# A decoder kernel: one expert sum instead of two, stores ahead of low parts, and the residual's tokens and bias added by transfers

**Profile.** One profiled execution on the slowest core, in us unless ns is written; L12 is line 12 of the kernel. 1 busy time (PEld: TensorE's weight loads), 2 busy tenths in 40 slices (PEclk: granted clock), 3 DMA queues, 4 the chain that ended last, 5 costly groups with the idle time before them and its releaser, 6 DMA issues. The chain is left out here.

```text
span 2081.6 us, 32781 instructions
## 1 busy us (share of the span) xinstructions
PE 1597.3 (77%) x10699; PEld 1020.5 (49%) x10700; DVE 1205.7 (58%) x2875; ACT 804.3 (39%) x1600; POOL 680.9 (33%) x819
## 2 busy tenths in 40 slices
PE   3169878686998776869977778799875924999992
PEld 2024357534343664344446643443573424888882
DVE  7167565444883754367737443776543473877783
ACT  3026642232465333415644233166432542333331
POOL 6000043433000453410005434000321063877774
PEclk9669999888899998969999889699997957999996
DMA  3920010753000135520010544100305241434346
GB/s 135 149 25 2 2 47 16 166 85 104 1 2 4 52 53 137 89 83 2 2 42 15 98 119 90 55 2 2 105 15 122 92 121 31 65 64 65 62 66 111
DMA packets 99409, 129.89 MB, mean 62 GB/s; under 512 B 37252, under 2 KB 80412, under 8 KB 97332
## 3 DMA queue, kind: packets, MB, share of 16 engines
q1 hardware_dynamic: 69844, 69.45, 15.2%
q0 software_dynamic: 29424, 58.64, 14.2%
HBM read 85.77 MB, written 49.93 MB: 65 GB/s over the span
## 5 line engine op out<-in xcount | busy, mean ns | idle before, releaser
L1053 ACT ACTIVATE probs<-psa 128x512 f32<-128x512 f32 (+3 forms) x928 | 427.8, 516 | 471.1 <-PE psa L1383 282.2
L1180 DVE TENSOR_REDUCE negp<-psd 128x1 f32<-128x512 f32 (+3 forms) x768 | 384.7, 552 | 177.7 <-PE psd L1374 145.7
L1372 PE MATMUL psd<-ks,qs 96*128 96x512 bf16 (+3 forms) x768 | 268.3, 364 | 82.7 <-PEq L401 60.7
L1380 PE MATMUL psa<-qs,ks 98*128 98x512 bf16 (+3 forms) x768 | 251.9, 343 | 20.3 <-DMA qs<-mrow 14.0
L1321 PE MATMUL psv<-probs,v 128*32 128x512 f32 (+4 forms) x2048 | 235.7, 535 | 0.0
L879 POOL CAST mpiece<-negp 128x16 bf16<-128x16 f32 (+1 forms) x48 | 9.7, 202 | 644.4 <-DVE negp L1165 340.6
L1372 PEld LDWEIGHTS psd<-ks,qs 96*128 96x128 bf16 x768 | 77.2, 101 | 255.5 <-DVE negp L1180 135.7
L1185 DVE TENSOR_REDUCE negp<-psd 128x2 f32<-128x308 f32 x256 | 112.8, 474 | 121.4 <-PE psd L1472 119.1
L1380 PEld LDWEIGHTS psa<-qs,ks 98*128 98x128 bf16 x768 | 75.8, 100 | 91.8 <-ACT probs L1053 35.4
L1374 PE MATMUL psd<-hide_q,identb 128*128 128x128 bf16 x512 | 120.7, 239 | 0.0
L471 ACT CAST actT_hi<-psd 128x512 fp32r<-128x512 f32 x96 | 52.9, 588 | 156.9 <-PE psd L465 156.7
(11 more groups left out here) (280 smaller groups left out, 3969.2 us busy)
## 6 DMA issues: line engine op xcount, KB each, us to landing
qs<-xq_pieces SPq DMA_DIRECT2D x96, 128.0 KB, 6.7
qk_pieces<-piece POOLq DMA_DIRECT2D x24, 384.0 KB, 3.6
ks<-qk_pieces POOLq DMA_DIRECT2D x36, 256.0 KB, 4.8
qs<-qk_pieces POOLq DMA_DIRECT2D x144, 64.0 KB, 2.8
w_raw<-w SPq DMA_DIRECT2D x16, 512.0 KB, 4.5
xq_pieces<-piece POOLq DMA_DIRECT2D x16, 384.0 KB, 6.0
moe_second_sum<-moe_tokens SPq DMA_DIRECT2D x33, 128.0 KB, 2.6
y<-x SPq DMA_DIRECT2D x4, 1024.0 KB, 7.9
```

The costliest lines, as they stand in the source:

```text
L1053: nc.scalar.activation(probs[:, n % PR, off:], psa[:, n % NA, off:], ACT.Exp, scale=D ** -0.5).then_inc(exp_done, 1)
L1180: nc.vector.tensor_reduce(negp[:, slot_, a // CH, at:at + 1], psd[:, u % ND, 0:b - a], AX.X, ALU.max, negate=True).then_inc(d_free, 1)
L1372: last = nc.tensor.matmul(bank[:, 0:bnd - a], qs[0:KS, i // TPC, h, i % TPC * P:(i % TPC + 1) * P], ks[0:KS, h, a:bnd], start=True, stop=n ...
L1380: last = nc.tensor.matmul(bank[:, off:], ks[0:KSM, h, j * P:(j + 1) * P], qs[0:KSM, c, h, off:], start=True, stop=not diag)
```

**Starting point.**

| | us |
|---|---|
| median of 3 runs (lowest to highest) | 2085.3 (2080.62 to 2088.29) |
| the profiled execution: time, span | 2083.36, 2081.6 |
| busy in the span: TensorE, VectorE, ScalarE, GpSimd | 1597.3, 1205.7, 804.3, 680.9 |
| first and last start of the add of `xr` (L978), four of them, median each | 296.6 and 1501.1, 4.632 |
| end of the expert weights' low parts on VectorE, start of the first table fetch | 1718.79, 1728.86 |
| start of the first transposes, of the first low part and of the first matmuls of the expert loop | 1741.40, 1742.51, 1743.08 |
| starts of three gathers near the end of the loop | 2039.37, 2043.56, 2047.48 |
| starts of the last two adds of the loop | 2049.52, 2051.61 |
| landing of the last add after its issue | 3.57 |

**Task.**

```python
h = _layernorm(x)                                # batch, 1024 tokens, 256 channels
a = h + attention(layernorm(h))                  # 16 heads, causal
m = a + new_gelu(layernorm(a) @ w_fc.T + b_fc) @ w_mlp_proj.T + b_mlp_proj
x = x + m
x = x + cross_attention(ctx, layernorm(x))       # 154 keys, masked
xt = layernorm(x)
ew, ei = top_k(xt @ gate_w, 2); ew = softmax(ew) # two experts of eight for each token
o = gelu(xt @ w1[e] + b1[e]) @ w2[e] + b2[e]
y = layernorm(xt + o) * ln_g[e] + ln_b[e]
x = x + sum over the two experts of ew * y
```

**Modification.** The second sum `moe_second_sum`, its clearing and the eight joining transfers are gone; every block adds into `out`. Since two blocks of different experts can hold the same token, the block map gets a third row, a count for the semaphore of the add one block back: it asks for that add only where a block is the first of an expert (or beyond the last block in use, or among the first three), and otherwise for the one two earlier, which has landed already. GpSimd reads this count with a register load in every block. The slot stores now come before the first eight low parts, the other eight come behind the barrier, on VectorE, and GpSimd makes none; table fetches and first gathers also come behind the barrier. In each batch `xr` is loaded during self-attention into other memory, gets the bias there from GpSimd, is stored to DRAM, and is added to `res` by two transfers with addition, of 512 KB each.

```diff
+ADD_AFTER = sum(e[0] == "st" for e in SELF[:SELF.index(("pieces", UNITS[-2]))]) + 1
...
-    xr, hid, rest2, piece2, ctx_s = overlay(r_at, ("xr", [P, NT, C], F32), ("hid", [P, 3, CH], F32), ("rest2", [P, KC, S2], F32),
+    hid, rest2, piece2, ctx_s = overlay(r_at + NT * C * 4, ("hid", [P, 3, CH], F32), ("rest2", [P, KC, S2], F32),
                                             ("piece2", [P, 3, KC, S2], BF16), ("ctx_s", [P, KC, S2W], F32))
     v = place("v", [P, NT, VW], F32)
-    un = place("un", [P, 2, CH], F32, at=act_at)
+    un, xr = overlay(act_at, ("un", [P, 2, CH], F32), ("xr", [P, NT, C], F32))
...
-                if not more:
-                    for n in range(N // P + 1):
-                        sp.dma_start(acc_dram[n * P:(n + 1) * P, :], y_dram[N:N + P, :]).then_inc(acc_clear, 16)
-
+                    if row == UNITS[-3]:
+                        load_x(sp, xr, b, xr_in)
                 sp.wait_ge(sum_done, N_SUM)
-                load_x(sp, xr, b, xr_in)
                 if more:
                     load_x(sp, y0, b + 1, x_in)
...
-                maximum_pieces(pool, SELF, 0)
+                def tokens_and_bias(n):
+
+                    if n == ADD_AFTER:
+                        pool.wait_ge(xr_in, 16)
+                        nc.gpsimd.tensor_tensor(xr[:], xr[:], bml_s[:].unsqueeze(1).to_broadcast([P, NT, C]), ALU.add).then_inc(xb_ready, 1)
+                        pool.wait_ge(xb_ready, 1)
+                        pool.dma_start(xb_dram, xr[:]).then_inc(xb_out, 16)
+
+                maximum_pieces(pool, SELF, 0, tokens_and_bias)
                 for c in range(NCH):
                     inverse_deviation(pool, NORMS["y2", c], 1e-10, c)
+                pool.wait_ge(xb_out, (b + 1) * 16)
+                pool.sem_inc(xb_passed, 1)
+                for c in range(NCH):
+                    part = slice(c * TPC, (c + 1) * TPC)
+                    pool.wait_ge(ln_done, NORMS["y2", c] + 1)
+                    pool.dma_start(res[:, part, :], xb_dram[:, part, :], accum_op=ALU.add, max_dma_last_dim=4096).then_inc(xa_in, 16)
                 scatter(range(NT // 2))
 
-                pool.wait_ge(ln_done, NORMS["y2", NCH - 1] + 1)
-                pool.wait_ge(xr_in, 16)
-                pool_once(pool, nc.gpsimd.tensor_tensor(res[:], res[:], xr[:], ALU.add))
-                nc.gpsimd.tensor_tensor(res[:], res[:], bml_s[:].unsqueeze(1).to_broadcast([P, NT, C]), ALU.add).then_inc(xa_ready, 1)
-                pool.wait_ge(xa_ready, 1)
                 for k in range(KC):
                     piece_three(pool, k, piece2[:, 2, k], rest2[:, k], piece2[:, 1, k], xk_p2, xk_pieces)
...
-                if not more:
-                    for e in range(EARLY_LOW):
-                        pool.wait_ge(expert_high, e + 1)
-                        nc.gpsimd.tensor_tensor(expert_lo[0][:, e, :], expert_raw[0][:, e, :], expert_hi[0][:, e, :].bitcast(F32),
-                                                ALU.subtract).then_inc(expert_low, 1)
-                    pool.wait_ge(expert_low, EARLY_LOW)
...
+                act.wait_ge(xb_out, (b + 1) * 16)
...
-                if not more:
-                    expert_highs(range(0, E // 2))
                 for c in range(NCH):
                     high_parts(act, FIRST["y4T", c], actT, c)
                 if not more:
-                    expert_highs(range(E // 2, E))
+                    expert_highs(range(E))
...
-                dve.wait_ge(xa_ready, 1)
+                dve.wait_ge(xa_in, (b + 1) * (NCH * 16))
...
+    def low_of_expert(dve, n):
+
+        w, e = EXPERT_LOADS[n]
+        nc.vector.tensor_tensor(expert_lo[w][:, e, :], expert_raw[w][:, e, :], expert_hi[w][:, e, :].bitcast(F32), ALU.subtract).then_inc(expert_low, 1)
...
-            sp.wait_ge(slots_filled, 1)
-            for n in range(AHEAD):
-                fetch(sp, 0, n)
...
             scatter(range(NT))
+            pool.sem_inc(slots_sent, 1)
             pool.wait_ge(slots_out, (B + 1) * SCATTERS * 16)
-            pool.sem_inc(slots_filled, 1)
-            for n in range(GATHER_AHEAD):
-                gather(pool, 0, n)
...
+            step(nc.vector.tensor_scalar(second[:], starts[:], float(P), None, ALU.add))
+            step(nc.vector.tensor_tensor(second[:], by_block(first), second[:], ALU.is_ge))
+            step(nc.vector.tensor_tensor(second[:], second[:], mine[:], ALU.mult))
+            step(nc.vector.tensor_reduce(same[:], second[:], AX.X, ALU.add))
+            step(nc.vector.scalar_tensor_tensor(out=same[:], in0=first[:], scalar=3.0 * P, in1=same[:], op0=ALU.is_ge, op1=ALU.mult))
+            step(nc.vector.tensor_scalar(chain_i[:], chain_i[:], -2, None, ALU.bitwise_and))
+            step(nc.vector.tensor_scalar(chain[:], chain_i[:], 8.0, None, ALU.mult))
+            step(nc.vector.scalar_tensor_tensor(out=map_f[:, 2:3], in0=same[:], scalar=-16.0, in1=chain[:], op0=ALU.mult, op1=ALU.add))
             nc.vector.tensor_copy(map_i[:], map_f[:]).then_inc(map_ready, 1)
-            for n, (w, e) in enumerate(EXPERT_LOADS[EARLY_LOW:], EARLY_LOW):
-                if n >= E:
-                    dve.wait_ge(raw_hi, n - E + 1)
-                nc.vector.tensor_tensor(expert_lo[w][:, e, :], expert_raw[w][:, e, :], expert_hi[w][:, e, :].bitcast(F32), ALU.subtract)
+            dve.wait_ge(slots_sent, 1)
+            for n in LOWS_FIRST:
+                low_of_expert(dve, n)
...
-    sums_dram = (out, acc_dram)
-    joined = sem("moe_joined")
...
+    def wait_other_experts(pool, i, n):
+
+        if not isinstance(i, int) or n > 0:
+            k = slice(n, n + 1) if isinstance(i, int) else bass.ds(i * U + n, 1)
+            pool.wait_ge(added[(n - 1) % 2], pool.value_load(block_map[0:1, 2, k], min_val=16, max_val=M // 2 * 16))
...
+            for n in range(AHEAD):
+                fetch(sp, 0, n)
...
                 wait_landed(pool, i, n - 2)
+                wait_other_experts(pool, i, n)
                 apart(pool)
-                nc.gpsimd.indirect_dma_start(out=sums_dram[n % 2], out_offset=bass.IndirectOffsetOnAxis(ap=table[:, n % U, 0:1], axis=0),
+                nc.gpsimd.indirect_dma_start(out=out, out_offset=bass.IndirectOffsetOnAxis(ap=table[:, n % U, 0:1], axis=0),
                                              in_=y_out[:, n % 4, :], in_offset=None, compute_op=ALU.add).then_inc(added[n % 2], 16)
...
+            for n in range(GATHER_AHEAD):
+                gather(pool, 0, n)
             loop(pool, step)
             deviation(0, BLOCKS - 1)
             add(0, BLOCKS - 2)
             add(0, BLOCKS - 1)
             for n in range(2):
                 pool.wait_ge(added[n], BLOCKS // 2 * 16)
-            for n in range(NCH * B):
-                part = slice(n * CH, (n + 1) * CH)
-                pool.dma_start(out[part, :], acc_dram[part, :], accum_op=ALU.add, max_dma_last_dim=8192).then_inc(joined, 16)
-            pool.wait_ge(joined, NCH * B * 16)
...
+            for n in range(E, len(EXPERT_LOADS)):
+                low_of_expert(dve, n)
             x_low(0, 0)
...
+            pe.wait_ge(expert_low, len(EXPERT_LOADS))
             up(0, 0, expert[0])
```

More of the change, by code:

```diff
@@ L218 @@
 EARLY = EXPERT_LOADS[:12]
-EARLY_LOW = 6
 NORMS_QKV = {"y0": 0, "y1": 1}
@@ L272, in build @@
     expert_id = place("expert_id", [P, E], F32)
-    block_map = place("block_map", [1, 2, BLOCKS + U], I32)
+    block_map = place("block_map", [1, 3, BLOCKS + U], I32)
     slot, entry = place("slot", [P, TOP, NT], U32), place("entry", [P, NT, TOP, 2], U32)
@@ L356, in build @@
     y_dram = nc.dram_tensor("moe_tokens", [N + P, C], F32).ap()
-    acc_dram = nc.dram_tensor("moe_second_sum", [N + P, C], F32).ap()
     slots_dram = nc.dram_tensor("moe_slots", [SLOTS, 2], U32).ap()
     xk_dram = nc.dram_tensor("xk_pieces", [P, 3, KC, S2], BF16).ap()
+    xb_dram = nc.dram_tensor("tokens_and_bias", [P, NT, C], F32).ap()
     y0_dram = nc.dram_tensor("next_residual", [P, NT, C], F32).ap()
     slots_out, next_in = sem("slots_out"), sem("next_in")
+    xb_out, xa_in = sem("xb_out"), sem("xa_in")
     next_out, xq_out = [sem(f"next_out{n}") for n in range(2 * KC * NCH)], [sem(f"xq_out{n}") for n in range(NCH * KC)]
@@ L369, in build @@
     pre = [empty_ready, cleared, lo_dve, lo_pool, loaded, consts, whi, *wl.values(), mload, mdone, xh_full, xh_free]
-    acc_clear = sem("acc_clear")
     x_in, x_out, y4_out, xr_in, ctx_in = sem("x_in"), [sem(f"x_out{c}") for c in range(NCH)], sem("y4_out"), sem("xr_in"), sem("ctx_in")
@@ L389, in build @@
     mrow_in = [sem(f"mrow_in{n}") for n in range(MR)]
-    res_ready, xa_ready = sem("res_ready"), sem("xa_ready")
+    res_ready, xb_ready, xb_passed = sem("res_ready"), sem("xb_ready"), sem("xb_passed")
     fc_full, gelu_done, hid_hi, hidT_ready = (sem(n) for n in ("fc_full", "gelu_done", "hid_hi", "hidT_ready"))
@@ L393, in build @@
         "chosen_ready", "gap_ready", "gap_exp", "scattered"))
```

(41 more changed lines are left out.)

**Predicted.** VectorE's low parts, awaited by TensorE, were taken to bound the MLP, and GpSimd to be nearly full in the loop. 24.6 - 4 + 3 + 24.4 - 7 = 41 us less, 2044 us; predicted 2043, 8 in 10 within 2026 to 2062.

**Effect.** Faster: a run takes 2.7% less time than it did.

The changed kernel takes 2028.1 us (median of 4 runs, 2025.8 to 2034.5) against 2086.8 us, a ratio of 0.9729 with a 95% interval of 0.9699 to 0.9759. The profiled execution took 2027.5 us with a span of 2025.8 us, 55.8 us less than the span before.

What follows compares the result with a forecast made beforehand.

Steps and rivals of the forecast that it cites:

- the two big terms: MLP and end of the expert loop: 24.6 us less over four batches and 24.4 us less at the end.
- GpSimd's additions hold up VectorE in the MLP: MLP: five low parts took 13.09 us beside GpSimd's additions; back at usual rhythm, 6.1 us less a batch, 24.6 in four.
- The bias addition in self-attention: Self-attention, where VectorE reads PSUM: GpSimd's bias add moved there was charged 4 us for all four batches.
- The stage ahead of the loop: Ahead of the expert loop: with low parts behind them, four slot stores get 1 us each back; forecast 3 us less.
- The register load in each block: Expert loop: GpSimd is nearly full, so the load costs 0.1 us for each of 72 blocks, 7 us.
- The waits for the add one block back: Expert loop: waits mostly over when asked for; the last add starts 3.6 us behind its forerunner, not 2.1, costing 1.5 us.
- The joining transfers: End of the kernel: eight transfers from 2055.75 to 2081.6 vanish, 25.9 us less, of which 24.4 remain after the last add's wait.

**Why the prediction held, and which of its terms did not.**

The forecast was 2043 us (2026 to 2062) and 42 us faster; measured were 2028.1 us and 58.7 us faster. The direction and the two big terms held; several small ones were wrong, and one was not seen. The main cause of the gain is that GpSimd no longer works on SBUF while VectorE makes low parts or norm results from SBUF: 27.6 us in the four MLPs and 7.9 us at the last norm of the last batch. The second cause is the end without joining transfers, 23.3 us, of which waits in the loop take 8.6 back. The terms of the forecast sum to 41 us and the two profiled executions differ by 55.8. Of the 14.8 us between these, 7.9 are the last norm, 4 the bias addition charged in self-attention, 3 the MLPs, and 6.4 are placed by no term; 3.8 ahead of the loop and 2.7 in the loop and its end go the other way. That these errors, most of them one way, stay within the range of the forecast by 2 us is partly luck.

- **GpSimd's additions hold up VectorE in the MLP, 24.6 us.** Right, and measured at 27.6: an MLP went from about 56.3 to 49.4 us. The forecast took five low parts that had lasted 13.09 us down to their usual rhythm, 6.1 us a batch, and the first eight low parts of an MLP do take 6.2 us less from the start of the first to that of the last. The other 0.7 us come behind them, where TensorE's mean granted clock over the MLP was 0.91 to 0.94 before and 0.97 after; that the clock causes them is not shown. With the old additions put back alone the four MLPs took 225.6 us and not 197.7, and the kernel 37.0 us more. With two additions of the same shape on memory that nobody reads put into each MLP of the changed kernel, one low part took 4.34 us and not 0.69, and the four MLPs took 17 us more, so it is the operation beside it, and no wait for its result. By the Trainium skill, page "SBUF — State Buffer", section "Who interferes with whom", VectorE and GpSimd share one port pair, held by one of them for a whole instruction, and a VectorE instruction with at most one SBUF input outside its two-port modes does not meet GpSimd. The traces agree: subtractions with one input in PSUM kept their 1.28 us for two beside GpSimd's 4.92 us.
- **The step that was missing: GpSimd's low parts of expert weights in batch 3.** The forecast took their removal only as more work for VectorE. But four of them (9.39 us) ran beside four norm results on VectorE, which took 9.47 us and not 1.38, with TensorE waiting for them. The stretch from the last head of cross-attention to the expert stage fell from 38.4 to 30.5 us. With these low parts alone moved to VectorE in the kernel before it was 28.0 us, and the kernel took 2081.9 us beside 2088.5. In that execution TensorE also had a higher granted clock behind the norm (0.97 and not 0.50), and VectorE waited some 3 us less for it, so not all of the 10.4 us is the hold-up.
- **The bias addition in self-attention, 4 us charged.** Too much. It runs there for 4.50 us, but from the first row of maxima to the last head self-attention took 146.6 us on average before and 146.9 after, 1 us for four batches, and single batches differ by more than that. The reason given, that VectorE reads PSUM there, is only part of it: during the addition VectorE ran one copy of 0.21 us out of PSUM and was otherwise idle.
- **The stage ahead of the loop, 3 us less.** Wrong: the first add comes 63.6 us after the stage's start and not 62.8, and in four other kernels with the changed kernel's stores and low parts there it came 60.9 to 70.3 us after it. The 4 us that the stores were to win did not come, because the signal behind them is given 13 us before the last store starts, so the low parts run beside stores as before. With a wait for the landed stores the last store ended 4 us earlier, yet the kernel took 9.7 us more by the medians, since the low parts then lie behind the landing. What the barrier waits for is the landing. The first low part of the loop's tokens does come 2.9 us earlier after the stage's start (41.5 us, 44.5 before), but the second gather, now also behind the barrier and beside VectorE's low parts at 1.93 us, uses up 2.2 us of that before the first matmuls. The rest goes with TensorE's clock, which the forecast leaves out: it rose from its lower level (1.2 GHz) to its higher one (2.4 GHz) 3.9 us after the first of these matmuls before and 8.9 us after it now, and matmuls of the second block took 0.63 us each and not 0.39.
- **The register load in each block, 7 us charged.** Wrong, next to nothing: in blocks of one expert the adds come 3.96 and 4.19 us apart in turn, and 3.92 and 4.19 before, and from the eleventh to the 66th add the loop took 0.8 us more.
- **The waits for the add one block back, 1.5 us charged at the last add.** Too small: from first to last add the loop took 8.6 us more, 5.9 of them in the last six intervals, mostly at blocks beyond those in use, where every add asks for the one before. I compared the landing of the last add (3.57 us, where the median add took 3.8) with the interval (4.1 us) and left out the 0.8 us between a landing and the next start; 3.8 and 0.8 us are 4.6. When every add waited, the loop took 338.7 us and not 299.4. With the second sum put back and no such waits it took 291.0. That the two terms of the forecast, 7 us for the load and 1.5 for the wait, sum to about the same is luck.
- **The joining transfers, 25.9 us.** Right in kind, 23.3 measured: I counted from the start of the joining, but from the start of the last add to the end it is 30.0 us before and 6.7 after. With the second sum put back alone, it was 30.5 us and the kernel took 16.2 us more.

Of the 55.8 us between the two profiled executions 6.4 lie in none of these. 4.9 of them are between the MLP and the first row of maxima of cross-attention: 229.7 us over four batches before and 224.8 after. In four other kernels with the transfers this stretch took 225.5 to 230.0 us, and in two others with the additions in the MLP 227.9 and 232.2, so chance can make as much. Undoing the residual part cost 9 us more by the medians than its MLPs explain, so some of it may belong to the change; that stays open.

**What to carry to other kernels.**

Before moving work to GpSimd, or judging it free because GpSimd idles, lay its timeline beside VectorE's: any VectorE group whose mean is twice its usual time beside a GpSimd operation, and for which others wait, is a gain to be had, and there may be more than one such place. Here the cure was to move the work to where VectorE is idle, or to a transfer; VectorE instructions with one input in PSUM also kept their time beside a GpSimd addition (1.28 us for two). A chain of transfers that wait for each other runs at landing plus the restart, here 3.8 us and 0.8 to 0.9, so compare that sum with the loop's interval, and count the padded blocks too. A signal in GpSimd's program behind its transfers did not wait for them (it came 13 us before the last one started): wait for their own counts, and check first whether issuing or landing is what others wait for.

**What the runs showed of the hardware that was not expected.**

- A semaphore increment that stands behind sixteen indirect stores in GpSimd's program was given at least 13 us before the last store began.
- The slot stores landed 6.1 to 12.1 us after issue in the changed kernel, and this differs between executions of the same code: the first table fetch, which waits for it, came 33.4, 38.3 and 40.2 us after the stage's start in three kernels with the same stage. The start of the loop moves with it: the first add came 63.6, 66.6 and 70.3 us after the stage's start.

The timings of all sixteen stores in the changed kernel, from the view of that source line:

```profile
L418 POOL DMA_INDIRECT moe_slots<-entry,slot x16: 954/961/1971, 1656.8 to 1679.9; - x16
...
DMA to landing us min/median/max: 6.1/9.8/12.1
```

- Four norm results with a single tensor input in SBUF were held up by GpSimd's subtractions as well (9.47 us, and 1.38 with these subtractions moved away), not only operations with two.
